# The causal mask of score tiles 0 and 1 moved from ScalarE's copies to products on TensorE

## The chip, the cores and the metric

One Trainium2 chip, one of its cores. The metric is the device time of one execution in microseconds; the kernel is one program, unrolled, that does the whole layer.

## The reference, cut to what matters

A transformer layer on 16 sequences of 512 tokens of width 128: attention, add and layer norm, then an expert FFN, add and layer norm.

```python
q = X @ Wq.T + bq; k = X @ Wk.T + bk; v = X @ Wv.T + bv
scores = einsum('bie,bje->bij', q, k) / sqrt(E)
scores = where(j > i, -inf, scores)          # i: query, j: key
attn = softmax(scores, axis=-2)              # over the queries
x = layernorm(x + attn @ v)
# FFN: two shared blocks, relu squared, and 8 routed experts of width 64 (top 2 of 8 by a gate)
x = layernorm(x + routed(x) + shared(x))
```

The softmax goes over the queries (axis -2), so a row of keys is normalised along the queries, and the mask lets key j see queries i >= j only.

## The kernel before, in words

All work is cut by sequence (`s[0]` to `s[15]`), and in a sequence by tiles of 128 tokens (`NT` = 4). Scores are made with the keys on the partitions: score tile j (`scores(q, j)`) is 128 keys by the queries from 128 j on, so 512, 384, 256 and 128 columns for j = 0 to 3. Only its first 128 columns hold masked places. A tile stands in a bank of PSUM: tiles 0 and 2 in `bank_s[0]`, 1 and 3 in `bank_s[1]` (sequences 0 and 1 have tiles 2 and 3 in `bank_h`).

The mask comes in by one of two ways. In sequences 0 and 1, TensorE makes the scores (L1297) and then adds a product of the identity and a 128 x 128 mask in bf16 (`ident16`, `mask16`; L1299), which adds -1e30 in the masked places. In sequences 2 to 15, ScalarE copies a mask (`mask_wide`, zero from column 128 on) over the whole width of the tile into the bank ahead of the scores (`lay_mask`, L507), and TensorE's score product adds to that (L1303). The copy waits for the exponentials that read the bank last (`exp_done`), and the product for the copy (`mask_laid`).

After a score tile is made, VectorE takes its maximum over the queries (`key_max`, L869) and works out a shift (`key_shift`, L875) with a column that the value product carries (`values` on TensorE, L1286; `keep_values` on VectorE, L864). ScalarE does the exponentials with that shift (`exponentials`, L496). GpSimd scales the values by the sums (`scale_values`, L371), and TensorE multiplies (`attend`, L1314).

Four sequences are in work at a time. The order of the work on each engine is written out by hand: a `step(A, B, C, D)` on each engine, where A is the sequence whose scores are made, B the one whose attention is finished, C and D those in the FFN. For k = 4 to 13 the step stands in a loop; sequences 2, 3, 14 and 15 have it written out with the same calls. The parts of it that the prediction speaks of:

- TensorE: `project(A)` (L1272), `up_block(D, 5)`, `attend(B)`, `down_block(D, 2)`, `down_block(D, 3)` (L1373, f16 products of 128 columns), `up_block(C, 0)` (L1357, f16 products of 512 columns), `values(A, 0)`, `scores(A, 0)`, `up_block(C, 1)`, `down_block(D, 4)` (L1382), `scores(A, 1)`, `values(A, 1)`, `down_block(D, 5)`, `turn_x1(B)` (L1321), `up_block(C, 2)`, `turn_root(C)` (L1341), `scores(A, 2)`, `up_block(C, 3)`, `scores(A, 3)`, `down_block(C, 0)`, `up_block(C, 4)`, `down_block(C, 1)`, `gate_logits(B)` (L1332).
- VectorE, from its wait for score tile 0 on: `key_max(A, 0)`, two short links of the routing, `keep_values(A, 0)`, `key_shift(A, 0)`, `normalise_y(B)` (L925), `key_max(A, 1)`, `keep_values(A, 1)`, `add_experts(D)` (L932, waits for `down_block(D, 5)`), `key_shift(A, 1)`, the statistics of z, `gated(C, 2)` (L852), `key_max` and `key_shift` of tiles 2 and 3, `keep_x1T_low(B)` (L858), on which TensorE's `gate_logits(B)` waits.
- ScalarE: `keep_projection(A)`, `square(D, 5)`, `lay_mask(A, 0)`, `shared_relu(C, 0)` (L552, waits for `up_block(C, 0)`), `square(C, 0)`, `lay_mask(A, 1)`, `shared_relu(C, 1)`, `guess_root(C)` (L523, waits for GpSimd's `routing_weight`, L321), `square(C, 1)`, `exponentials(A, 0)`, `spread_root(C)`, `lay_mask(A, 2)`, `exponentials(A, 1)`, `keep_rootT(C)` (L538; `gated(C, 2)` waits for it), `lay_mask(A, 3)`, and more.

Of the kernel before, what the change touches and what calls it, by code (L numbers as in the profile page):

```python
# [39 lines left out]
def layer_program(nc, X, XT, Wq, Wk, WvT, bq, bk, bv, gateT, gate_bias, up, down, out):  # L40
    SEQ, T, E = X.shape
    NT = T // P
# [10 lines left out]
    with ExitStack() as ctx:  # L53
# [6 lines left out]
        def sem(name):  # L60
            return ctx.enter_context(nc.semaphore(name))
# [103 lines left out]
        mask_laid, wide_set = sem("mask_laid"), sem("wide_set")  # L165
        exp_done, inv_set, o_made = sem("exp_done"), sem("inv_set"), sem("o_made")
# [18 lines left out]
        def after(eng, signal, per, k, n):  # L185

            count = k * per + n
            if not isinstance(count, int) or count > 0:
                eng.wait_ge(signal, count)
# [11 lines left out]
        s = [Seq(k, k % 4, k % 2, k // 2) for k in range(SEQ)]  # L201

        def is_one_of(q, *numbers):

            return isinstance(q.k, int) and q.k in numbers

        def score_bank(q, j):

            return bank_h[j % 2] if j >= 2 and is_one_of(q, 0, 1) else bank_s[j % 2]
# [238 lines left out]
        def _(act):  # L448
# [39 lines left out]
            def keep_projection(q):  # L488
                after(act, w_made, 1, q.k, 1)
                act.activation(wT[:], bank_a[:], ACT.Identity, bias=c_sb[:, 0:1]).then_inc(w_kept, 1)  # L490

            def exponentials(q, j):
                n = T - P * j
                after(act, shift_set, NT, q.k, j + 1)
                after(act, o_made, 1, q.k, 0)
                act.activation(probsT[:, S_AT[j]:S_AT[j] + n], score_bank(q, j)[:, 0:n], ACT.Exp,  # L496
                               bias=shift[:, j:j + 1], accum_out=prob_sum[:, j:j + 1]).then_inc(exp_done, 1)

            def lay_mask(q, j):

                if is_one_of(q, 0, 1):
                    return
                n = T - P * j
                if is_one_of(q, 2) and j == 0:
                    act.wait_ge(wide_set, 2)
                after(act, exp_done, NT, q.k, j - 1 if j >= 2 else j + 1 - NT if is_one_of(q, 2) else j - 1)
                act.copy(score_bank(q, j)[:, 0:n], mask_wide[:, 0:n]).then_inc(mask_laid, 1)  # L507

            def keep_x1T_high(q):
# [10 lines left out]
            def guess_root(q):  # L520

                after(act, weight_set, 1, q.k, 1)
                act.activation(log_weight[:], weight[:], ACT.Ln, bias=weight_floor[:, 0:1]).then_inc(log_set, 1)  # L523
                after(act, log_set, 1, q.k, 1)
                after(act, root_set, 4, q.k, 0)
                act.activation(root_guess[:], log_weight[:], ACT.Exp, scale=-0.5).then_inc(guess_set, 1)
# [22 lines left out]
            def shared_relu(q, b):  # L549
                after(act, h_made, NB, q.k, b + 1)  # L550
                after(act, r2_set, NB, q.k, b - 1)
                act.activation(g_sb[b % 2][:], bank_h[b % 2][:], ACT.Relu).then_inc(relu_set, 1)  # L552

            def square(q, b):

                after_gated(act, q, b)
                after_r2_read(act, q, b - 3)
                if is_split(q, b):
                    i = SPLIT.index(b)
                    act.activation(r2[b % 3][:], g_sb[b % 2][:], ACT.Square)  # L560
                    after(act, down_done, NB, q.k, SPLIT[i - NSLOT] + 1 + (i - NSLOT) // NS * NB)
                    act.activation(r2_parts[i % NSLOT][:, HI], g_sb[b % 2][:], ACT.Square).then_inc(r2_set, 1)  # L562
                else:
                    act.activation(r2[b % 3][:], g_sb[b % 2][:], ACT.Square).then_inc(r2_set, 1)  # L564

            def step(A, B, C, D):
                keep_projection(A)
                square(D, 5)
                lay_mask(A, 0)
                shared_relu(C, 0)  # L570
                square(C, 0)
                lay_mask(A, 1)
                shared_relu(C, 1)
                guess_root(C)
                square(C, 1)
                exponentials(A, 0)
                spread_root(C)
                lay_mask(A, 2)
                exponentials(A, 1)
                keep_rootT(C)  # L580
                lay_mask(A, 3)
                keep_x1T_high(B)
                square(C, 2)
                exponentials(A, 2)
                exponentials(A, 3)
                gate_exponential(B)
                square(C, 3)
                square(C, 4)
                normalise_z(D)
# [15 lines left out]
            exponentials(s[1], 3)  # L605
            gate_exponential(s[0])
            keep_projection(s[2])
            lay_mask(s[2], 0)
            shared_relu(s[0], 0)
            square(s[0], 0)  # L610
            lay_mask(s[2], 1)
            shared_relu(s[0], 1)
            guess_root(s[0])
            square(s[0], 1)
# [12 lines left out]
            square(s[0], 4)  # L627
            keep_projection(s[3])
            square(s[0], 5)
            lay_mask(s[3], 0)  # L630
            shared_relu(s[1], 0)
            square(s[1], 0)
            lay_mask(s[3], 1)
            shared_relu(s[1], 1)
            guess_root(s[1])
            square(s[1], 1)
# [17 lines left out]

            keep_projection(s[SEQ - 2])
            square(s[SEQ - 5], 5)
            lay_mask(s[SEQ - 2], 0)
            shared_relu(s[SEQ - 4], 0)
            square(s[SEQ - 4], 0)
            lay_mask(s[SEQ - 2], 1)  # L660
            shared_relu(s[SEQ - 4], 1)
            guess_root(s[SEQ - 4])
            square(s[SEQ - 4], 1)
# [13 lines left out]
            normalise_z(s[SEQ - 5])  # L677
            keep_projection(s[SEQ - 1])
            square(s[SEQ - 4], 5)
            lay_mask(s[SEQ - 1], 0)  # L680
            shared_relu(s[SEQ - 3], 0)
            square(s[SEQ - 3], 0)
            lay_mask(s[SEQ - 1], 1)
            shared_relu(s[SEQ - 3], 1)
            guess_root(s[SEQ - 3])
            square(s[SEQ - 3], 1)
# [544 lines left out]
        def _(pe):  # L1231
# [58 lines left out]
            def scores(q, j):  # L1290
                n = T - P * j
                if j == 3 and is_one_of(q, 0):
                    pe.wait_ge(setup_kept, 3)
                after(pe, w_kept, 1, q.k, 1)
                if is_one_of(q, 0, 1):
                    after(pe, exp_done, NT, q.k, j + 1 - NT)
                    pe.matmul(score_bank(q, j)[:, 0:n], wT[:, j * P:(j + 1) * P], xT[q.par][:, j * P:T], start=True, stop=False,  # L1297
                              skip_group_check=True)
                    pe.matmul(score_bank(q, j)[:, 0:P], ident16[:], mask16[:], start=False, stop=True,  # L1299
                              skip_group_check=True).then_inc(s_made, 1)  # L1300
                else:
                    after(pe, mask_laid, NT, q.k, j + 1 - 2 * NT)
                    pe.matmul(score_bank(q, j)[:, 0:n], wT[:, j * P:(j + 1) * P], xT[q.par][:, j * P:T], start=False, stop=True,  # L1303
                              skip_group_check=True).then_inc(s_made, 1)

# [293 lines left out]
```

## Time and profile before

| what | us |
|---|---|
| median of 2 runs | 290.01 (289.93 to 290.08) |
| the profiled execution, its own time | 291.3 |
| span of that execution, first to last instruction | 289.4 |
| granted clock of TensorE in it | 0.991 of full speed |

A row of the timeline has the start in us from the span's first instruction, the length in us, the engine, the line, the operation, what it writes and reads with shapes, and how many instructions it stands for; in brackets, idle time of the engine ahead of it of 0.15 us or more, and what ended it. PE is TensorE, PEld its weight loads, DVE VectorE, ACT ScalarE, POOL GpSimd. The length of a matmul row holds the time in which results drain, which the next product covers, so the rows of PE overlap. An f32 product is two instructions.

### The profile page before, as it was taken

The page shows a single profiled execution, that of the slowest core. Times are in us where ns is not written, and L with a number is a line of the kernel's source. Part 1 is how long each engine was busy: PE and PEld are TensorE (multiplying, and loading weights), DVE is VectorE, ACT ScalarE, POOL GpSimd, SP SyncE. Part 2 cuts the span into 40 slices and gives each one's busy share as a digit, 9 for nine tenths or more (in the row PEclk, how much of TensorE's full clock was granted, in tenths as well). Part 3 has the DMA queues.
Part 4 walks back from the last instruction along what each step waited for, and adds up shares of the span by engine and source line. Part 5 has one row for each costly group of instructions (what it writes and reads, how often), then busy time and mean ns, then how long its engine had stood idle before and what let it go on. Part 6 is the DMA issues. An engine that isn't in the chain of part 4 may idle for free.

```text
span 289.4 us, 7261 instructions
## 1 busy us (share of the span) xinstructions
PE 269.4 (93%) x2321; PEld 208.0 (72%) x2321; DVE 241.5 (83%) x892; ACT 230.3 (80%) x560; POOL 161.6 (56%) x285
## 2 busy tenths in 40 slices
PE   8778889999999999999999999999999999998691
PEld 7465657777786877787877868777878778685481
DVE  0768779989899898999999898989999998987734
ACT  3243596998989898989989898989899898987760
POOL 3001354766748384756758484847567583848322
PEclk9979999999999999999999999999999999999998
DMA  4512111012040303021030303030220301010102
GB/s 104 187 39 60 50 29 46 4 33 81 1 111 1 111 0 111 2 66 45 10 103 3 109 2 110 2 107 6 43 68 2 109 6 36 2 36 3 36 1 72
DMA packets 20693, 14.10 MB, mean 49 GB/s; under 512 B 1456, under 2 KB 18352, under 8 KB 20656
## 3 DMA queue, kind: packets, MB, share of 16 engines
q1 hardware_dynamic: 20224, 13.25, 15.8%
q10 hardware_dynamic: 432, 0.39, 0.4%
q8 instruction: 18, 0.29, 0.4%
q14 instruction: 19, 0.16, 0.2%
HBM read 9.45 MB, written 4.19 MB: 47 GB/s over the span
## 4 chain that ended last, share of the span: by engine, by line
PE 75%; DVE 6%; issue 4%; ACT 3%; POOL 3%; POOLq 0%; DVEq 0%; ACTq 0%
PE bank_h L1357 17%; PE bank_y L1373 13%; PE bank_o L1314 12%; PE bank_s L1303 10%; PE bank_y L1382 8%; PE bank_a L1272 4%; PE bank_b L1341 2%; PE bank_a L1286 2%; PE bank_b L1332 2%; PE bank_o L1321 2%; PE bank_b L1286 2%; DVE x L925 1%; DVE neg_max L869 1%; PE bank_a L1382 1%; POOL vn L371 1%
## 5 line engine op out<-in xcount | busy, mean ns | idle before, releaser
L1357 PE MATMUL bank_h<-x1T,up_parts 128*128 128x512 f16 x276 | 74.3, 379 | 0.1
L314 POOL TENSOR_TENSOR r_parts<-r,r_parts 128x512 f16<-128x512 f32 x60 | 69.0, 1161 | 8.1 <-ACT r_parts L562 7.9
L852 DVE SCALAR_TENSOR_TENSOR g_sb<-bank_h,rootT 128x512 f32<-128x512 f32 x60 | 40.8, 681 | 10.8 <-PE bank_h L1357 8.1
L1373 PE MATMUL bank_y<-down_parts,r_parts 128*128 128x128 f16 x720 | 47.7, 219 | 1.1 <-POOL r_parts L314 1.1
L1373 PEld LDWEIGHTS bank_y<-down_parts,r_parts 128*128 128x128 f16 x720 | 44.0, 98 | 6.1 <-POOL r_parts L314 1.8
L1357 PEld LDWEIGHTS bank_h<-x1T,up_parts 128*128 128x128 f16 x276 | 25.8, 98 | 29.1 <-issue 15.4
L1314 PEld LDWEIGHTS bank_o<-vn,probsT 128*128 128x128 f32 x320 | 39.3, 197 | 5.8 <-POOL vn L371 2.6
L496 ACT ACTIVATE probsT<-bank_s,shift 128x512 f32<-128x512 f32 (+3 forms) x60 | 31.2, 522 | 15.0 <-DVE shift L875 13.9
L1314 PE MATMUL bank_o<-vn,probsT 128*128 128x128 f32 x320 | 40.1, 282 | 3.1 <-DVE vn L885 2.1
L1303 PE MATMUL bank_s<-xT,wT 128*128 128x512 f32 (+3 forms) x112 | 40.5, 443 | 0.6 <-ACT bank_s L507 0.6
L560 ACT ACTIVATE r<-g_sb 128x512 f32<-128x512 f32 x60 | 37.4, 623 | 3.2 <-DVE g_sb L852 2.8
L562 ACT ACTIVATE r_parts<-g_sb 128x512 f16<-128x512 f32 x60 | 36.8, 614 | 0.0
L1382 PEld LDWEIGHTS bank_y<-down_unit,r 128*128 128x128 f32 x264 | 33.6, 192 | 2.6
L1382 PE MATMUL bank_y<-down_unit,r 128*128 128x128 f32 x264 | 35.0, 275 | 0.0
L869 DVE TENSOR_REDUCE neg_max<-bank_s 128x1 f32<-128x512 f32 (+3 forms) x60 | 29.5, 491 | 5.0 <-PE bank_s L1303 5.0
L552 ACT ACTIVATE g_sb<-bank_h 128x512 f32<-128x512 f32 x32 | 18.9, 589 | 16.2 <-PE bank_h L1357 16.2
L338 POOL TENSOR_TENSOR var_eps<-mean_var,eps_ln 128x4 f32<-128x4 f32 x16 | 3.2, 199 | 49.0 <-DVE mean_var L905 49.0
L545 ACT ACTIVATE z_out<-z_sb,z_shift,rstd 128x128 f32<-128x128 f32 x60 | 24.6, 482 | 0.0
L507 ACT COPY bank_s<-mask_wide 128x512 f32<-128x512 f32 (+3 forms) x56 | 23.9, 426 | 0.0
L564 ACT ACTIVATE r<-g_sb 128x512 f32<-128x512 f32 x36 | 22.3, 620 | 1.4 <-DVE g_sb L852 0.9
L307 POOL TENSOR_TENSOR diff<-masked 128x256 f32<-128x256 f32 x16 | 9.8, 612 | 23.0 <-DVE masked L823 23.0
L1303 PEld LDWEIGHTS bank_s<-xT,wT 128*128 128x128 f32 x112 | 16.9, 191 | 5.5 <-issue 5.5
(144 smaller groups left out, 502.9 us busy)
## 6 DMA issues: line engine op xcount, KB each, us to landing
x_sb<-X SPq DMA_DIRECT2D x16, 256.0 KB, 3.1
xT<-XT SPq DMA_DIRECT2D x15, 256.0 KB, 3.0
out<-z_out SPq DMA_DIRECT2D x15, 256.0 KB, 2.4
up_sb<-up SPq DMA_DIRECT2D x1, 384.0 KB, 3.5
down_sb<-down SPq DMA_DIRECT2D x1, 384.0 KB, 4.0
xT<-XT ACTq DMA_DIRECT2D x1, 256.0 KB, 3.3
out<-z_out SPq DMA_DIRECT2D x2, 128.0 KB, 1.8
wk_sb<-Wk ACTq DMA_DIRECT2D x1, 64.0 KB, 2.0
```

Of the source, the lines that this page charges most:

```text
L314: pool.tensor_tensor(r2_parts[i % NSLOT][:, LO], r2[b % 3][:], r2_parts[i % NSLOT][:, HI], ALU.subtract)\
L496: act.activation(probsT[:, S_AT[j]:S_AT[j] + n], score_bank(q, j)[:, 0:n], ACT.Exp, bias=shift[:, j:j + 1], accum_out=prob_sum[:, j:j + 1] ...
L545: last = act.activation(z_out[q.par][:, t, :], z_sb[:, t, :], ACT.Identity, bias=z_shift[:, t:t + 1], scale=rstd[1][:, t:t + 1])
L560: act.activation(r2[b % 3][:], g_sb[b % 2][:], ACT.Square)
L562: act.activation(r2_parts[i % NSLOT][:, HI], g_sb[b % 2][:], ACT.Square).then_inc(r2_set, 1)
L852: dve.scalar_tensor_tensor(out=g_sb[b % 2][:], in0=up_bank(q, b)[:], scalar=0.0, in1=rootT[:], op0=ALU.max, op1=ALU.mult).then_inc(g_set, 1)
L869: dve.reduce_max(neg_max[:, j:j + 1], score_bank(q, j)[:, 0:T - P * j], AX.X, negate=True).then_inc(max_set, 1)
L1303: pe.matmul(score_bank(q, j)[:, 0:n], wT[:, j * P:(j + 1) * P], xT[q.par][:, j * P:T], start=False, stop=True, skip_group_check=True).then ...
L1314: last = pe.matmul(bank_o[:, t * E:(t + 1) * E], probsT[:, at:at + P], vn[:, j, :], start=(j == 0), stop=(j == t))
L1357: last = pe.matmul(up_bank(q, b)[:], up_parts[:, w, b], x1T[q.par][:, x], start=(n == 0), stop=(n == 2))
L1373: last = pe.matmul(bank_y[:, t * E:(t + 1) * E], r2_parts[i % NSLOT][:, r, t * P:(t + 1) * P], down_parts[:, w, i], start=(b == 0 and t == ...
L1382: last = pe.matmul(bank[:, t * E:(t + 1) * E], r2[b % 3][:, t * P:(t + 1) * P], down_unit[:, b], start=(b == 0 and (t == 0 or t == 2 and i ...
```

## The change

The masks of tiles 0 and 1 go the way of sequences 0 and 1 in all sequences: the score product, then the product of identity and mask. Their `lay_mask` calls are gone, 28 in all (14 sequences by two), and TensorE has 28 more products. The masks of tiles 2 and 3 stay ScalarE's copies into the bank. `scores(q, 0)` and `scores(q, 1)` now wait for the exponentials that read the bank last, in place of `mask_laid`, which counts two for a sequence from here on. The calls of `lay_mask(., 0)` and `lay_mask(., 1)` are taken out of ScalarE's step and of the written-out sequences 2, 3, 14 and 15 in the same way.

```diff
@@ lay_mask, ScalarE
-                if is_one_of(q, 2) and j == 0:
+                if is_one_of(q, 2) and j == 2:
                     act.wait_ge(wide_set, 2)
-                after(act, exp_done, NT, q.k, j - 1 if j >= 2 else j + 1 - NT if is_one_of(q, 2) else j - 1)
+                after(act, exp_done, NT, q.k, j - 1)
                 act.copy(score_bank(q, j)[:, 0:n], mask_wide[:, 0:n]).then_inc(mask_laid, 1)
@@ step, ScalarE
                 keep_projection(A)
                 square(D, 5)
-                lay_mask(A, 0)
                 shared_relu(C, 0)
                 square(C, 0)
-                lay_mask(A, 1)
                 shared_relu(C, 1)
@@ scores, TensorE
-                if is_one_of(q, 0, 1):
-                    after(pe, exp_done, NT, q.k, j + 1 - NT)
+                if is_one_of(q, 0, 1) or j < 2:
+                    after(pe, exp_done, NT, q.k, j + 1 - NT if is_one_of(q, 0, 1) else j - 1)
                     pe.matmul(score_bank(q, j)[:, 0:n], wT[:, j * P:(j + 1) * P], xT[q.par][:, j * P:T], start=True, stop=False,
                               skip_group_check=True)
                     pe.matmul(score_bank(q, j)[:, 0:P], ident16[:], mask16[:], start=False, stop=True,
                               skip_group_check=True).then_inc(s_made, 1)
                 else:
-                    after(pe, mask_laid, NT, q.k, j + 1 - 2 * NT)
+                    after(pe, mask_laid, NT - 2, q.k, j + 1 - NT - 2)
```

## Rows read from the trace of the kernel before

**Rows 1.** The page, part 1: busy us (share of the span) and instructions of each engine.
```profile
PE 269.4 (93%) x2321; PEld 208.0 (72%) x2321; DVE 241.5 (83%) x892; ACT 230.3 (80%) x560; POOL 161.6 (56%) x285
```

**Rows 2.** Groups by line and shape, ScalarE: count, busy us, mean ns, idle before.
```profile
L507 ACT COPY bank_s<-mask_wide 128x512 f32<-128x512 f32 x14 | 8.2, 582 | 0.0
L507 ACT COPY bank_s<-mask_wide 128x384 f32<-128x384 f32 x14 | 6.6, 471 | 0.0
```

**Rows 3.** Timeline of TensorE, 148 to 182 us, the steady step.
```profile
149.29 0.61 PE L1286 MATMUL bank_b<-wvr,xT 128*128 128x129 f32 x4
149.73 1.06 PE L1382 MATMUL bank_y<-down_unit,r 128*128 128x128 f32 x8
...
153.26 0.46 PE L1303 MATMUL bank_s<-xT,wT 128*128 128x128 f32 x2
153.55 0.83 PE L1373 MATMUL bank_y<-down_parts,r_parts 128*128 128x128 f16 x12
154.22 0.81 PE L1357 MATMUL bank_h<-x1T,up_parts 128*128 128x512 f16 x3
154.87 0.83 PE L1373 MATMUL bank_y<-down_parts,r_parts 128*128 128x128 f16 x12
155.65 0.44 PE L1332 MATMUL bank_b<-gate_parts,x1T 128*128 128x8 f16 x12
...
162.21 1.02 PE L1303 MATMUL bank_s<-xT,wT 128*128 128x512 f32 x2
163.07 0.81 PE L1357 MATMUL bank_h<-x1T,up_parts 128*128 128x512 f16 x3
...
178.17 1.02 PE L1303 MATMUL bank_s<-xT,wT 128*128 128x512 f32 x2
```

**Rows 4.** Timeline of TensorE, 0 to 60 us: sequence 1's mask, sequence 2.
```profile
23.11 0.22 PE L1299 MATMUL bank_s<-mask,ident 128*128 128x128 bf16 x1
23.16 0.66 PE L1286 MATMUL bank_b<-wvr,xT 128*128 128x129 f32 x4
23.67 1.84 PE L1251 MATMUL bank_y<-warm 128*128 128x128 bf16 x30
...
35.52 0.88 PE L1303 MATMUL bank_s<-xT,wT 128*128 128x384 f32 x2 [0.39 <-ACT bank_s L507]
...
38.02 0.66 PE L1321 MATMUL bank_o<-ident,x 128*128 128x128 f32 x4 [1.17 <-DVE x L925]
```

**Rows 5.** Timeline of VectorE, 145 to 156 us, the steady step.
```profile
147.30 0.69 DVE L869 TENSOR_REDUCE neg_max<-bank_s 128x1 f32<-128x512 f32 x1 [0.39 <-PE bank_s L1303]
...
150.42 0.41 DVE L864 TENSOR_TENSOR v_sb<-bank_b,bvr 128x258 f32<-128x258 f32 x1
150.83 0.75 DVE L932 SCALAR_TENSOR_TENSOR z_sb<-bank_y,ffn_unit,x 128x512 f32<-128x512 f32 x1
...
154.83 0.68 DVE L858 TENSOR_TENSOR x1T<-bank_o,x1T 128x512 f16<-128x512 f32 x1
```

**Rows 6.** Timeline, 114 to 122.5 us: VectorE in the one disturbed step.
```profile
116.24 0.43 DVE L864 TENSOR_TENSOR v_sb<-bank_a,bvr 128x258 f32<-128x258 f32 x1 [0.25 <-issue]
...
118.56 0.41 DVE L864 TENSOR_TENSOR v_sb<-bank_b,bvr 128x258 f32<-128x258 f32 x1
...
118.90 0.74 DVE L932 SCALAR_TENSOR_TENSOR z_sb<-bank_y,ffn_unit,x 128x512 f32<-128x512 f32 x1
```

**Rows 7.** Timeline, 150 to 170 us: ScalarE and GpSimd in the steady step.
```profile
151.34 0.37 ACT L507 COPY bank_s<-mask_wide 128x256 f32<-128x256 f32 x1
...
151.79 0.58 ACT L496 ACTIVATE probsT<-bank_s,shift 128x384 f32<-128x384 f32 x1
...
161.96 0.60 ACT L552 ACTIVATE g_sb<-bank_h 128x512 f32<-128x512 f32 x1 [0.87 <-PE bank_h L1357]
...
164.33 0.24 POOL L321 TENSOR_TENSOR weight<-chosen,weight_inv 128x32 f32<-128x32 f32 x1 [0.37 <-DVE weight_inv L845]
...
164.60 0.32 ACT L523 ACTIVATE log_weight<-weight,weight_floor 128x32 f32<-128x32 f32 x1
```

More of the change, by code:

```diff
@@ L607, in _ @@
             keep_projection(s[2])
-            lay_mask(s[2], 0)
             shared_relu(s[0], 0)
             square(s[0], 0)
-            lay_mask(s[2], 1)
             shared_relu(s[0], 1)
@@ L629, in _ @@
             square(s[0], 5)
-            lay_mask(s[3], 0)
             shared_relu(s[1], 0)
             square(s[1], 0)
-            lay_mask(s[3], 1)
             shared_relu(s[1], 1)
@@ L656, in _ @@
             square(s[SEQ - 5], 5)
-            lay_mask(s[SEQ - 2], 0)
             shared_relu(s[SEQ - 4], 0)
             square(s[SEQ - 4], 0)
-            lay_mask(s[SEQ - 2], 1)
             shared_relu(s[SEQ - 4], 1)
@@ L679, in _ @@
             square(s[SEQ - 4], 5)
-            lay_mask(s[SEQ - 1], 0)
             shared_relu(s[SEQ - 3], 0)
             square(s[SEQ - 3], 0)
-            lay_mask(s[SEQ - 1], 1)
             shared_relu(s[SEQ - 3], 1)
```

## The prediction

> **What bounds the kernel now.** I read the busy shares first, then the groups by line, then the timeline of TensorE, of VectorE and of ScalarE over one step, and the start of the program last. TensorE is busy for 269.4 of 289.4 us, VectorE for 241.5, ScalarE for 230.3 [rows 1]. So an edit that takes work from ScalarE and gives work to TensorE starts from the wrong side. But a share is no proof, so the steady step has to be looked at instruction by instruction.
>
> The step repeats every 15.96 us: score tile 0 of one sequence starts at 162.21, that of the next at 178.17 [rows 3]. TensorE's products follow one another almost without a hole, and from the distance of their starts (not from the length, which holds a drain that the next product covers) one reads the price of each: 12 f16 products of 128 columns from 153.55 to 154.22 are 0.056 us each; the four f32 instructions of a value product from 149.29 to 149.73 are 0.11 each; tile 0's scores, 512 columns in f32, take 0.86 (162.21 to 163.07) [rows 3]. Two holes are left in a step. The 12 products that start at 154.87 should be through after 0.67, and the gate's logits start only after 0.78, 0.11 late. The last score tile (153.26 to 153.55) takes 0.29 where two f32 instructions of 0.11 make 0.22, 0.07 too much; 0.18 together [rows 3]. The hole at the logits ends with VectorE's `keep_x1T_low`, which starts at 154.83 and takes 0.68, so it ends at 155.51 [rows 5].
>
> So the step is a relay of two engines. VectorE waits 0.39 us until TensorE has made score tile 0 (maximum at 147.30). From there VectorE is in line until `add_experts` at 150.83. Does that one wait for TensorE? Its distance from the instruction ahead (150.42) is 0.41 [rows 5]. In the one disturbed step, where VectorE had started an instruction 0.25 late for no cause that the profile shows, the same distance is 0.34 (118.56 to 118.90) [rows 6]: there VectorE was the late one. So in the usual step `add_experts` waits some 0.07 for TensorE's `down_block(D, 5)`. Then VectorE runs on without a wait to `keep_x1T_low`, TensorE waits 0.11 for that, and is in line until it makes the next score tile 0. Every nanosecond that TensorE gets between the gate's logits and `down_block(D, 5)` thus lengthens the step by as much, and the holes behind it don't absorb it, since VectorE moves with it.
>
> **What is removed.** 28 copies of ScalarE, 14 of 512 columns at 582 ns and 14 of 384 at 471, 14.8 us of its time [rows 2]. Do they end any wait? In the steady step ScalarE sits idle for 0.87 us behind the copy of tile 0, until TensorE's up product is made (161.96). Behind the copy of tile 1 the relu is in line, but what follows it, `guess_root` at 164.60, waits for GpSimd's routing weight (164.33, 0.24 long) [rows 7], and this hangs on VectorE's relay: what the relu gains is waited for there. Further on, `exponentials(A, 1)` starts at 151.79, where the copy ahead of it (151.34, 0.37 long) had ended at 151.71: it waits 0.08 for VectorE's shift [rows 7], and that shift stands behind `add_experts`. So a ScalarE that is early doesn't make `keep_rootT` or the copies of tiles 2 and 3 earlier. I value the removal at zero in a step. In the first masked sequence (2), TensorE waits 0.39 for the copy of tile 1 at 35.52; but its next wait but one, 1.17 us until 38.02, is for `normalise_y` of VectorE [rows 4], and what is saved at the first is waited for at the second. Zero as well; the bounds are zero and 0.39 saved.
>
> **What is added.** 28 products of the identity and the mask, bf16, 128 columns. The trace has them in sequences 0 and 1. One starts at 23.11 and the next product at 23.16 [rows 4]: 0.05, by starts that are rounded to 0.01, so it may be the 0.056 of the f16 stream, and I take that. Their own weights are loaded under the score product and cost nothing. What comes behind is another matter. Tile 1's mask has the same value product behind it in each step (`values(A, 1)`), so it costs 0.056 + 0.06 = 0.11 to 0.12. Tile 0's mask has `up_block(C, 1)` behind it, whose weights are f16; a stream of f16 products of 128 columns, each with weights of its own, runs at 0.056 a piece [rows 3], so such a load hides behind a product of this length. It costs 0.056. Bounds for what follows tile 0's mask: zero, and 0.06 if it were like the f32 case.
>
> The Trainium skill (TensorE: Matmul & The Clock Gate, LDWEIGHTS) has a load's time go by its columns alone, columns over 1.2 GHz; for 128 columns I work out 107 ns as an estimate from it, for every type. By that the f32 row above is as it should be, but each of the two masks would leave some 50 ns open, 0.21 us a step in place of 0.17 and 2.8 us in all. The f16 stream at 0.056 with a load in each product speaks against that for tile 0's mask. That page's section on weight-path modes has loads of 128 columns that aren't FP32 run faster, and there the trace agrees.
>
> **The waits that move.** `scores(A, 0)` and `scores(A, 1)` wait for the exponentials of tiles 2 and 3 of the sequence before in place of a mask copy. These were read in the step before: the copy of tile 0's mask that stood behind them is long done when the product starts, and ScalarE did it after the exponentials. No cost; what is queued behind such a wait would be all of TensorE. The maxima of tiles 0 and 1 now wait for the mask product too. Tile 0's moves 0.056, which is in the relay; tile 1's has room, as its maximum stands in VectorE's line behind `normalise_y`. The second wait that would be late, the turn of x1, gets 0.11 to 0.17 more room, as TensorE comes later to it. The later tiles 2 and 3 are as they were, with their copies.
>
> **The sum.** 0.056 + 0.056 + 0.06 = 0.17 us for a step, all of it between the logits and `down_block(D, 5)`, so all in the relay. Sequences 3 to 15 are 13 steps; sequence 2's masks lie in the 1.17 us hole. 13 x 0.17 = 2.2 us. The clock doesn't come into it: the granted one is 0.991 of full speed over the span now, and TensorE gets more to do, not less. The profiled execution took 291.3 us for a span of 289.4, so I expect 291.6 as span and 293.5 as its time. The median of the runs is 290.01, 1.3 below the profiled one; profiling adds that, and the difference of 2.2 holds for both: 290.0 + 2.2 = 292.2 us, slower by 0.8%. About 2% is what a measurement of this kernel can tell from no change, so this counts as within.
>
> **Rivals.**
> A, the mask of tile 1 is absorbed. If `add_experts` isn't held by TensorE, the 0.11 of tile 1 fall into the 0.18 us of holes, and only tile 0's 0.056 is left: 13 x 0.056 = 0.7, 290.7 us. For it: the holes are there, and the hold is only 0.07 long, read from two distances. Against: 0.41 against 0.34 is far above the 0.01 to which these starts are rounded. 0.13.
> B, not slower: ScalarE is the releaser in the relay. TensorE's last score tile waits for the copy of tile 3's mask, the root's rows for a copy of ScalarE ahead of it, and VectorE's gated product for that. If ScalarE's own line (and not the shift from VectorE) sets these, then 0.9 us less of copies ahead of them takes both holes away: 0.17 - 0.18 = -0.01 a step, -0.1 us, 289.9; with 0.39 from sequence 2 on top 289.5. It decides from the point at which `exponentials(A, 1)` no longer waits for the shift. Against: it does wait, 0.08 us in each step, and two waits, for the up product and for the routing weight, stand between the removed copies and it. 0.08.
> C, the loads behind both masks stand open: the 0.06 behind tile 0's mask as well, 0.056 + 0.06 for each of the two, 13 x 0.23 = 3.0, 293.0 us. This is where the rule on LDWEIGHTS leads. For it: the f32 row; against it: the f16 stream. 0.10.
> Left: something not seen here, such as a program whose instructions come late more often: the late instruction of the disturbed step was 0.25 late [rows 6], and it would need 14 more of them for 2% (5.8 us, less the 2.2). 0.03.
> My forecast has 0.66.
>
> **How the numbers follow.** The forecast alone goes from 291.8 to 292.6 (0.14 to 0.20 a step); one disturbed step more or less adds 0.25 on each side. A at 290.7 and C at 293.0 are to be held, B is not. So 290.6 to 293.2. Faster by over 2% (below 284.2) has no case: 0.01. Slower by over 2% (above 295.8) has only what is unseen: 0.02. Within 2%: 0.97.
>
> **What would show it.** In the profile after: the mask product's line has 36 instructions in place of 8; ScalarE's copies of 512 and 384 columns are gone and it idles about 1.4 us ahead of the first relu in place of 0.87. The distance of two score tiles 0 is 16.13 us in place of 15.96. Score tile 0 to `up_block(C, 1)` is 0.92 in place of 0.86; the value product behind tile 1's mask keeps 0.51. `add_experts` still stands 0.41 behind the instruction ahead of it, and the hole at the logits is still 0.11: if that hole has closed, A is right. If the step is shorter than 15.96, it is B; if the up product behind the first mask takes 0.70 and not 0.65, C. ScalarE's busy time falls by 11 to 15 us (its instructions overlap by 0.1). The prediction is wrong if the step grows by less than 0.10 or by more than 0.25.

## The result, and the profile after

| | before | after |
|---|---|---|
| median of the runs taken with the result | 291.07 us (18 runs, 289.46 to 293.89) | 294.11 us (19 runs, 291.58 to 296.54) |
| ratio of undisturbed runs | | 1.009 (1.0059 to 1.0122) |
| fastest run | 289.46 | 291.58 |
| span of the profiled execution | 289.4 | 291.2 |

The change makes the kernel slower, by 0.9% on the ratio, 2.6 us on 290. The forecast was 2.2 us or 0.8%, which lies in the interval of the ratio; the fastest runs differ by 2.1. But the forecast time of 292.2 us and its range of 290.6 to 293.2 miss the median of 294.11: the same kernel before had a median of 290.01 in two runs and of 291.07 in eighteen. (The ratio leaves out one disturbed run on each side, and the means of the others, 291.17 and 293.81, give 1.009 as well; the medians lie 3.0 apart with or without that run.) The times of one kernel lie in clusters up to 1.5 us apart (under "The runs' own spread"), so a median jumps by as much.

The page of the changed kernel, part 1, for [rows 1]:

```profile
PE 272.0 (93%) x2349; PEld 209.5 (72%) x2349; DVE 241.6 (83%) x892; ACT 220.0 (76%) x532; POOL 161.6 (55%) x285
```

TensorE has its 28 products more and 2.6 us more of work, ScalarE 28 instructions and 10.3 us less, just outside the forecast 11 to 15. The span follows TensorE. Its timeline in the steady step, to be read against [rows 3]:

```profile
155.64 0.83 PE L1363 MATMUL bank_y<-down_parts,r_parts 128*128 128x128 f16 x12
156.42 0.44 PE L1322 MATMUL bank_b<-gate_parts,x1T 128*128 128x8 f16 x12
...
162.97 1.02 PE L1287 MATMUL bank_s<-xT,wT 128*128 128x512 f32 x2
163.83 0.22 PE L1289 MATMUL bank_s<-mask,ident 128*128 128x128 bf16 x1
163.89 0.81 PE L1347 MATMUL bank_h<-x1T,up_parts 128*128 128x512 f16 x3
164.54 1.05 PE L1372 MATMUL bank_y<-down_unit,r 128*128 128x128 f32 x8
...
166.07 0.22 PE L1289 MATMUL bank_s<-mask,ident 128*128 128x128 bf16 x1
166.13 0.66 PE L1276 MATMUL bank_b<-wvr,xT 128*128 128x129 f32 x4
166.63 1.06 PE L1372 MATMUL bank_y<-down_unit,r 128*128 128x128 f32 x8
...
179.11 1.02 PE L1287 MATMUL bank_s<-xT,wT 128*128 128x512 f32 x2
```

The step is 179.11 - 162.97 = 16.14 us, 0.17 to 0.18 above the 15.96 of before (16.13 was forecast). Tile 0's mask: 163.83 to 163.89, and the up product behind it keeps its 0.65. Tile 1's: 166.07 to 166.13, and the value product behind it takes 0.50 in place of 0.44. The hole at the logits is what it was: 0.78 from 155.64 to 156.42, 0.11 over the 0.67 of the twelve products. So the terms of the sum for a step stand as they were forecast, one by one.

VectorE in the same step, for [rows 5], then ScalarE, for [rows 7]:

```profile
151.07 0.41 DVE L854 TENSOR_TENSOR v_sb<-bank_b,bvr 128x258 f32<-128x258 f32 x1
151.59 0.75 DVE L922 SCALAR_TENSOR_TENSOR z_sb<-bank_y,ffn_unit,x 128x512 f32<-128x512 f32 x1
```
```profile
162.73 0.60 ACT L552 ACTIVATE g_sb<-bank_h 128x512 f32<-128x512 f32 x1 [1.35 <-PE bank_h L1347]
```

ScalarE's relief is idle time, as forecast: 1.35 us ahead of the relu in place of 0.87. But `add_experts` now stands 0.52 behind the instruction ahead of it, where the forecast said it would keep its 0.41. That is a reading that the forecast worked out wrongly even for its own theory: its maximum of tile 0 comes 0.056 later and the last down product 0.17, so the distance had to grow by 0.11.

### The profile page after: what moved, and what is told of

Its sections match the earlier page's. It is cut to its first block, busy times and chain, and to the rows that moved or that the text cites. A ratio compares the mean times of both kernels' runs of the same rounds, so it can differ in the third digit from the quotient of the medians.

```text
span 291.2 us, 7289 instructions
## 1 busy us (share of the span) xinstructions
PE 272.0 (93%) x2349; PEld 209.5 (72%) x2349; DVE 241.6 (83%) x892; ACT 220.0 (76%) x532; POOL 161.6 (55%) x285
## 4 chain that ended last, share of the span: by engine, by line
PE 79%; DVE 4%; issue 3%; POOL 3%; ACT 3%; POOLq 0%; DVEq 0%; ACTq 0%
PE bank_h L1347 18%; PE bank_y L1363 13%; PE bank_o L1304 12%; PE bank_y L1372 9%; PE bank_s L1287 7%; PE bank_a L1262 4%; PE bank_s L1293 3%; PE bank_b L1331 2%; PE bank_b L1276 2%; PE bank_o L1311 2%; PE bank_a L1276 2%; PE bank_b L1322 2%; PE bank_a L1372 1%; POOL vn L371 1%; PE bank_s L1347 1%
## 5 line engine op out<-in xcount | busy, mean ns | idle before, releaser
L1287 PE MATMUL bank_s<-xT,wT 128*128 128x512 f32 (+1 forms) x64 | 29.3, 541 | 0.0
L865 DVE TENSOR_SCALAR shift<-neg_max,v_sb 128x1 f32<-128x1 f32 x64 | 17.3, 271 | 2.9
L371 POOL TENSOR_TENSOR vn<-v_sb,prob_inv 128x512 f32<-128x512 f32 x15 | 15.6, 1039 | 5.7 <-DVE prob_inv L870 4.4
```

## The experiments

All steps below are read as the distance of two projections in the middle of the timeline of TensorE, 15.97 us for the kernel before and 16.13 for the change. They repeat to 0.01 us, also in executions whose whole times lie 3 us apart: 15.96 to 15.97 in the run without masks (289.62 us) and in the kernel before with idle products added (293.03 us). "Before" beside a run is the kernel before on the same chip in the same rounds.

### One mask at a time

```diff
 def scores(q, j):
-    if is_one_of(q, 0, 1):
+    if is_one_of(q, 0, 1) or j in ON_PE:      # ON_PE = (0,) in one run, (1,) in the other
```

`lay_mask` returns for the same j, and `mask_laid` counts three for a sequence.

> Only tile 0's mask is a product on TensorE; tile 1's stays ScalarE's copy. Step now 15.97 us before, 16.13 with the whole change. Relay theory (TensorE from the gate's logits to the last down product, then VectorE): the mask product costs its 0.056, the f16 weights behind it are hidden, so the step is 16.02 to 16.03 us and the time 13 x 0.056 = 0.7 us above before (ratio 1.0025). Rival (weights behind this mask stand open too): 0.11, step 16.08, 1.5 us. Rival (the cost comes from tile 0's later maximum and more than the product's own length): step above 16.08.

> Only tile 1's mask is a product on TensorE; tile 0's stays ScalarE's copy. Relay theory: 0.056 for the product and 0.055 for the f32 weights behind it, all ahead of the last down product, so the step is 16.08 us, 1.4 us above before (ratio 1.005). Rival (absorbed by the holes behind, as VectorE and not TensorE sets the step there): step 15.97 to 15.99, no difference.

Tile 0 alone, then tile 1 alone, timeline of TensorE, the step from one score tile 0 to the next:

```profile
161.61 1.02 PE L1297 MATMUL bank_s<-xT,wT 128*128 128x512 f32 x2
162.47 0.22 PE L1299 MATMUL bank_s<-mask,ident 128*128 128x128 bf16 x1
162.53 0.81 PE L1357 MATMUL bank_h<-x1T,up_parts 128*128 128x512 f16 x3
...
177.64 1.02 PE L1297 MATMUL bank_s<-xT,wT 128*128 128x512 f32 x2
```
```profile
162.58 1.02 PE L1303 MATMUL bank_s<-xT,wT 128*128 128x512 f32 x2
...
178.66 1.02 PE L1303 MATMUL bank_s<-xT,wT 128*128 128x512 f32 x2
```

16.03 and 16.08 between these rows, 16.02 and 16.08 between projections: 0.05 to 0.06 for tile 0's mask and 0.11 for tile 1's, and the two add up to the 0.17 of the change. Rivals A (absorbed) and C (both loads open) fall. By the clock on the wall, tile 0 gave 291.91 against 292.36 us, ratio 1.0002 (0.9969 to 1.0036), which holds neither 0.7 us nor nothing apart; tile 1 gave 294.13, ratio 1.0056 (1.0018 to 1.0094), in line with 1.005.

### The removal alone

This kernel leaves the masks of tiles 0 and 1 out altogether in sequences 2 to 15.

```diff
-                    pe.matmul(..., ident16[:], mask16[:], start=False, stop=True, ...).then_inc(s_made, 1)
+                    if is_one_of(q, 0, 1): pe.matmul(..., ident16[:], mask16[:], ...)   # ON_PE = (0, 1)
```

> The mask of tiles 0 and 1 of sequences 2 to 15 is left out altogether: no copy on ScalarE, no product on TensorE (their masked places are not masked). This is the removal alone. Relay theory: ScalarE's relief is worth nothing in a step, which stays at 15.97; the time is that of before, at best 0.4 us less from sequence 2. Rival (ScalarE's copies hold something back, and the change gains there what it loses on TensorE): step 15.93 or less, 0.5 us or more below before.

```profile
154.21 1.10 PE L1272 MATMUL bank_a<-xT,m_sb 128*128 128x512 f32 x2
...
170.17 1.10 PE L1272 MATMUL bank_a<-xT,m_sb 128*128 128x512 f32 x2
```

15.96: taking the two copies of a step from ScalarE is worth nothing. The time was 291.36 us, ratio 0.9970 (0.9932 to 1.0009), no difference that can be told. Rival B falls with this.

### The same products, behind the last down product

Two runs put mask products where the theory had VectorE as the engine that sets the end: on top of the copies, and in place of them.

```diff
+                    if j in (2, 3):           # first run: added; the copies of all tiles stay
+                        made = pe.matmul(score_bank(q, j)[:, 0:P], ident16[:], mask16[:], start=False, stop=True)
...
+    ON_PE = (2, 3)                            # second run: tiles 2 and 3 on TensorE, 0 and 1 copies
```

> The kernel before, with a mask product on TensorE added behind the scores of tiles 2 and 3 of sequences 2 to 15, on top of ScalarE's copy (the mask is added twice, which changes no result that matters). It gives TensorE as many products as the change does, but behind the last down product, where the relay theory has VectorE as the engine that sets the end: 2 x 0.056 fall into the holes of TensorE ahead of tile 3 and of the gate's logits (0.2 together), the step stays at 15.97 to 15.99 and the hole at the logits shrinks. Rival (TensorE is the bound throughout, every product counts): step 16.08, 1.4 us above before.

> The mirror of the change: the masks of tiles 2 and 3 as products on TensorE, those of tiles 0 and 1 stay ScalarE's copies. As many products as the change adds and as many copies fewer on ScalarE. Relay theory: the products stand behind the last down product, in TensorE's holes, so the step stays at 15.97 and the time is that of before. Rival (TensorE's sum is the bound): step 16.08, 1.4 us more. Rival (ScalarE's copy of tile 3 holds TensorE and that matters): step below 15.95.

TensorE in the run with both:

```profile
153.89 0.22 PE L1306 MATMUL bank_s<-mask,ident 128*128 128x128 bf16 x1
...
154.86 0.22 PE L1306 MATMUL bank_s<-mask,ident 128*128 128x128 bf16 x1
...
156.23 0.83 PE L1377 MATMUL bank_y<-down_parts,r_parts 128*128 128x128 f16 x12
156.96 0.44 PE L1336 MATMUL bank_b<-gate_parts,x1T 128*128 128x8 f16 x12
157.26 1.10 PE L1272 MATMUL bank_a<-xT,m_sb 128*128 128x512 f32 x2
...
173.23 1.10 PE L1272 MATMUL bank_a<-xT,m_sb 128*128 128x512 f32 x2
```

15.97. Two products more in each step, and the step doesn't know of them; the hole at the logits has shrunk from 0.11 to 0.06 (156.23 to 156.96 is 0.73). The second run has 15.97 too, and 291.39 us against 291.50, ratio 1.0001 (0.9966 to 1.0037); the first 292.70, ratio 1.0011 (0.9976 to 1.0046). So TensorE's sum isn't the bound: where a product stands decides whether it costs anything. And the mirror of the change is free where the change costs 0.17 a step. (0.06 of that 0.17 is the f32 product behind tile 1's mask. In the mirror f16 products stand behind both masks, so its share would be 0.11, and that is free.)

### Where TensorE hands over

The forecast had it at `down_block(D, 5)`. If so, an earlier last down product must shorten the step.

```diff
 # TensorE's step                          # VectorE's step
-    values(A, 1)                          -    keep_values(A, 1)
     down_block(D, 5)                           add_experts(D)
+    values(A, 1)                          +    keep_values(A, 1)
```

> The kernel before, with the value product of tiles 2 and 3 put behind the last down product on TensorE, and VectorE's keeping of its result behind the adding of the experts. Relay theory: the last down product is made 0.44 us earlier, so VectorE no longer waits for it (0.07 to 0.09 a step), and the step falls from 15.97 to 15.88 to 15.90: 1 us less. Rival (TensorE's sum is the bound): step unchanged at 15.97. Risk: the turn of the roots waits for VectorE's keeping of the values, and the step gets longer.

```profile
155.86 1.10 PE L1272 MATMUL bank_a<-xT,m_sb 128*128 128x512 f32 x2
...
171.81 1.10 PE L1272 MATMUL bank_a<-xT,m_sb 128*128 128x512 f32 x2
```

15.95 to 15.96, not 15.88 to 15.90: a miss. The wait of `add_experts` is gone (it starts 0.47 behind the maximum ahead of it, in line), and 0.01 is gained. The time was 291.26 us against 291.50, ratio 0.9982 (0.9951 to 1.0014). The same exchange in the changed kernel:

> The changed kernel with the same exchange as in the run before last (value product behind the last down product, keeping behind the adding). Relay theory: tile 1's mask and the weights behind it leave the part of the step that TensorE sets up to the last down product or get room there, so only tile 0's 0.056 is left, less the 0.08 that VectorE no longer waits: the step is 15.94 to 15.97 in place of 16.13, and the time that of before. Rival (TensorE's sum is the bound): step stays at 16.1 or more.

A miss again: the step stays at 16.12, the median is 294.35 us, ratio 1.0112 (1.0062 to 1.0162). The 0.11 of tile 1's mask counts, though `add_experts` waits for the last down product by only 0.07. In the mirror the exchange changed no more:

> The mirror (masks of tiles 2 and 3 on TensorE, 0 and 1 as copies) with the exchange. Relay theory: the step is that of the exchange alone plus what no longer fits in the holes, which the exchange has narrowed by 0.08 to some 0.12: 15.88 to 15.92, 0.7 to 1.2 us below before. Rival: TensorE's sum without holes is some 15.75 + 0.11 = 15.86 and other waits come up, so the step is 15.97 or more and nothing is gained over before.

It has a step of 15.96, 291.88 us, ratio 0.9977 (0.9939 to 1.0014).

What stands between the last down product, which doesn't hand over, and the mask of tile 2, which costs nothing? The turn of x1, an up product, the turn of the roots. So one turn of x1 was made twice.

```diff
                 for t in range(NT):
                     last = pe.transpose(bank_o[:, t * P:(t + 1) * P], x1[q.ring][:, t, :], ident[:])
+                if not is_one_of(q, 0, 1):
+                    last = pe.transpose(bank_o[:, t * P:(t + 1) * P], x1[q.ring][:, t, :], ident[:])
```

> The kernel before, with the last of the four turns of x1 made twice in sequences 2 to 15 (the same result again, an f32 transpose of 0.11 us). It stands behind the last down product and ahead of the turn of the roots. The exchange of the two products left the step at 15.96, so the place up to which TensorE sets the step is in question. Theory as predicted (up to the last down product): absorbed by the holes behind, step 15.97. New theory (up to the turn of the roots, by way of ScalarE's keeping of it and VectorE's gated product): the step is 16.08, 1.4 us more.

```profile
155.31 1.10 PE L1272 MATMUL bank_a<-xT,m_sb 128*128 128x512 f32 x2
...
171.38 1.10 PE L1272 MATMUL bank_a<-xT,m_sb 128*128 128x512 f32 x2
```

16.07, and 292.70 us against 291.57, ratio 1.0050 (1.0017 to 1.0082). A product of 0.11 behind the last down product and ahead of the turn of the roots costs 0.10. The rows between show the way it takes, TensorE, ScalarE, VectorE:

```profile
151.07 0.60 PE L1343 MATMUL bank_b<-ident,root_wide 128*128 128x128 f32 x4
151.71 0.58 ACT L538 COPY rootT<-bank_b 128x512 f32<-128x512 f32 x1
152.43 0.69 DVE L852 SCALAR_TENSOR_TENSOR g_sb<-bank_h,rootT 128x512 f32<-128x512 f32 x1 [0.15 <-ACT rootT L538]
```

The turn of the roots ends at 151.67, ScalarE keeps them 0.04 later, and VectorE's gated product waits for that. TensorE hands over at the turn of the roots. In the kernel before, the same place is nearly a tie:

```profile
151.71 0.60 PE L1341 MATMUL bank_b<-ident,root_wide 128*128 128x128 f32 x4
...
152.27 0.19 ACT L496 ACTIVATION_READ_ACCUMULATOR probsT<-bank_s,shift 128x1 f32 x1
152.36 0.58 ACT L538 COPY rootT<-bank_b 128x512 f32<-128x512 f32 x1
...
152.64 0.38 DVE L905 BATCH_NORM_AGGREGATE mean_var<-stats 128x2 f32<-128x6 f32 x4
153.07 0.69 DVE L852 SCALAR_TENSOR_TENSOR g_sb<-bank_h,rootT 128x512 f32<-128x512 f32 x1
```

The turn ends at 152.31, 0.05 ahead of `keep_rootT`. But ScalarE is in line too: `keep_rootT` stands 0.09 behind the last instruction of `exponentials(A, 1)`, which had waited for VectorE's shift, and that shift stands behind `add_experts`. So the last down product reaches `keep_rootT` as well, within some 0.01 of the turn of the roots. That is why the exchange, which takes only one of the two away, gains 0.01. Two runs then asked who carries it on: ScalarE's `keep_rootT`, or VectorE's own line up to `gated(C, 2)`, which reads the roots.

```diff
 # first run, ScalarE                      # second run, VectorE, statistics of z
+    lay_mask(A, 3)                             last = dve.bn_aggr(mean_var[n][:, t, :], stats[n][:, t, :])
     keep_rootT(C)                         +    if n == 1:
-    lay_mask(A, 3)                        +        last = dve.bn_aggr(spare[:, k % 2, :], stats[n][:, t, :])
```

> The kernel before, with ScalarE's copy of tile 3's mask put ahead of the keeping of the turned roots, so that the roots are kept about 0.2 us later. If ScalarE's keeping of the roots stands in the relay: step 16.12 to 16.17. If VectorE's own line sets the start of its gated product and the roots have 0.05 room or less behind it: nearly the same, 16.1. Rival (the relay goes from TensorE's last down product straight into VectorE and the roots have room): 15.97.

> The kernel before, with one more short instruction of VectorE (an aggregation of 0.066 us) in the statistics of z, between the adding of the experts and the gated product that reads the turned roots. If VectorE's own line is the one that sets the end: step 16.03. If it is tied with the path by way of the roots within some 0.03: 16.00 to 16.03. If only the roots' path counts and VectorE has room: 15.97.

The first, ScalarE and VectorE, and its step on TensorE:

```profile
154.43 0.27 ACT L507 COPY bank_s<-mask_wide 128x128 f32<-128x128 f32 x1
154.63 0.58 ACT L538 COPY rootT<-bank_b 128x512 f32<-128x512 f32 x1
```
```profile
154.57 0.38 DVE L905 BATCH_NORM_AGGREGATE mean_var<-stats 128x2 f32<-128x6 f32 x4
155.34 0.69 DVE L852 SCALAR_TENSOR_TENSOR g_sb<-bank_h,rootT 128x512 f32<-128x512 f32 x1 [0.39 <-PE bank_h L1357]
```
```profile
158.22 1.10 PE L1272 MATMUL bank_a<-xT,m_sb 128*128 128x512 f32 x2
...
174.53 1.10 PE L1272 MATMUL bank_a<-xT,m_sb 128*128 128x512 f32 x2
```

16.31, 0.14 to 0.19 more than the 16.12 to 16.17 expected: the copy has to wait for the exponential that reads its bank to be done (154.43 against 154.20 + 0.19 = 154.39), which it did under the cover of `keep_rootT` in the kernel before. `keep_rootT` starts 0.43 behind 154.20 and not 0.09, and the 0.34 is what the step gains. VectorE stands idle ahead of `gated(C, 2)`, which starts 0.13 after the roots are kept (154.63 + 0.58 = 155.21). (The row puts that wait down to TensorE's up product, since that came last of those whose record it could match; the product was made by 153.80. Here a releaser that was only inferred misleads.)

The second, VectorE and the step:

```profile
153.16 0.38 DVE L906 BATCH_NORM_AGGREGATE mean_var<-stats 128x2 f32<-128x6 f32 x4
153.46 0.15 DVE L908 BATCH_NORM_AGGREGATE spare<-stats 128x2 f32<-128x6 f32 x1
153.59 0.69 DVE L853 SCALAR_TENSOR_TENSOR g_sb<-bank_h,rootT 128x512 f32<-128x512 f32 x1
```
```profile
156.48 1.10 PE L1275 MATMUL bank_a<-xT,m_sb 128*128 128x512 f32 x2
...
172.44 1.10 PE L1275 MATMUL bank_a<-xT,m_sb 128*128 128x512 f32 x2
```

15.96: VectorE's own line from `add_experts` to the gated product has room for an instruction more. The relay runs from TensorE's turn of the roots through ScalarE's keeping of them into VectorE's gated product, and from there through `keep_x1T_low` to the logits. Each was one execution (297.29 and 293.94 us), which says nothing of their times beyond the steps.

The last run of this row shortens both paths: the exchange, and two of the four turns of x1 put behind the turn of the roots.

```diff
-    turn_x1(B)
+    turn_x1(B, (0, 1))
     up_block(C, 2)
     turn_root(C)
+    turn_x1(B, (2, 3))
```

> The exchange (value product of tiles 2 and 3 behind the last down product, adding of the experts ahead of the keeping), and besides two of the four turns of x1 put behind the turn of the roots, so that both paths are shortened: VectorE's line by 0.08 to 0.09, the path by way of the roots by up to 0.16. Two paths, tied: the step falls to 15.88 to 15.90 and the time by 1 us (ratio 0.9965). Rival (only the roots' path): 15.81 to 15.84. Rival (TensorE's sum with its own waits is the bound): 15.96.

```profile
155.04 1.10 PE L1272 MATMUL bank_a<-xT,m_sb 128*128 128x512 f32 x2
...
170.96 1.10 PE L1272 MATMUL bank_a<-xT,m_sb 128*128 128x512 f32 x2
```

15.92: shorter than before by 0.05, where 0.07 to 0.09 was expected. The likely third path is in the trace: `up_block(C, 2)` starts at 149.98 and keeps TensorE for 0.65, but the turn of the roots starts only at 150.76. It writes the bank that VectorE's `keep_values(A, 1)` reads, which the exchange has put later and which ended at 150.62, 0.14 before. No run took that away, so it isn't shown. The time was 291.19 us against 291.46, ratio 0.9990 (0.9951 to 1.0028): 0.05 in 13 steps is 0.6 us, which the time could not tell from nothing.

### The runs' own spread

The forecast missed its range by its base, so the spread was looked at as well. In the profiled execution of the kernel before, the timeline of TensorE and its windows show this in the start:

```profile
17.08 3.95 PE L1314 MATMUL bank_o<-vn,probsT 128*128 128x128 f32 x20 [2.06 <-DVE vn L885]
```
```profile
18.00:21.00 3.00, 3.00 (x16) 3.00 (x15) 1.00 (x4) 0.00 (x0) 0.00 (x0) 0.50 0.03 5
```

The columns are the stretch, its length, the busy time (and instructions) of TensorE, its weight loads, VectorE, ScalarE, GpSimd, then the granted clock, the share of the DMA engines and GB/s. From 18 to 21 us the granted clock is 0.50, the lower of TensorE's two levels, 1.2 GHz, after an idle time of 2.06 us that ended at 17.08. The first attention takes 3.95 us; at full clock it takes 2.50 (the last rows below). The profile of the changed kernel has its stretch in another place (0.79 over 25 to 33 us), that of the run with tile 0's mask alone had none in the start, and that of the run with tile 1's mask alone had a second one near the end:

```profile
277.00:281.00 4.00, 4.00 (x18) 2.87 (x17) 1.29 (x2) 1.85 (x3) 0.80 (x3) 0.57 0.00 0
```

The Trainium skill (TensorE: Matmul & The Clock Gate, HAM oscillation — how this bites in real kernels) has a wait for data ahead of a burst of products send the array back to half clock. This profile agrees as far as it goes, a wait of 2.06 us and then the lower level; but behind the same wait the first attention kept its 2.50 in five of the fifteen profiled executions that have it. The wait was filled with idle products, in both kernels.

```diff
+            keep_warm(32)
             turn_largest()
...
-            keep_warm(10)
+            keep_warm(42)
             attend(s[0])
```

> The kernel before with 64 more idle products (128 columns, bf16) in two waits of the start: 32 ahead of the turn of the largest weights, 32 ahead of the first attention. The profile of before has a stretch of 3.4 us at half the clock from 17.9 us on, behind a wait of 2.1 us. If such stretches in the start come from TensorE's idle time ahead of them and make the spread of the runs (289.5 to 294 us), this kernel has a smaller spread and a median 1 us or more below before. If they don't depend on it, the two medians and spreads are the same.

> The changed kernel with the same 64 idle products. If the stretches at half the clock come from idle time in the start, this one is 2.2 us above the run before it and closer to before than the change is (ratio 1.003 to 1.005); if they don't, the ratio is that of the change, 1.0075. Its step is 16.13 either way.

> The changed kernel as it is, on one chip and in the same rounds with the others. From the step (16.13 for 15.97, 13 times, with the first step on top) 2.2 us, ratio 1.0075. If the change made stretches at half the clock more frequent, the ratio is above 1.010 again.

The start of the kernel before with them, timeline of TensorE:

```profile
17.45 2.50 PE L1314 MATMUL bank_o<-vn,probsT 128*128 128x128 f32 x20 [0.27 <-DVE vn L885]
...
28.96 3.68 PE L1314 MATMUL bank_o<-vn,probsT 128*128 128x128 f32 x20 [0.69 <-POOL vn L371]
```

The first attention now has its 2.50, but the second, which took 2.50 before (30.04 in its timeline), takes 3.68. It would be easy to say that the filling moved the stretch. But the changed kernel, without it, has the same picture:

```profile
17.00 2.50 PE L1304 MATMUL bank_o<-vn,probsT 128*128 128x128 f32 x20 [2.06 <-DVE vn L875]
...
28.51 3.74 PE L1304 MATMUL bank_o<-vn,probsT 128*128 128x128 f32 x20 [0.69 <-POOL vn L371]
```

So the place changes from execution to execution anyway. The median with the idle products was 292.26 us against 291.57, ratio 1.0011 (0.9979 to 1.0043), so the expected gain of 1 us fell. The times were closer together, 291.0 to 293.1 in 12 runs where 35 of before had 289.6 to 294.4; so few runs don't settle that. The changed kernel with them had 293.39 us, ratio 1.0052 (1.0021 to 1.0083): 1.1 above the run with them before the change and not 2.2, another miss, and at the edge of the 1.003 to 1.005 expected. The changed kernel as it is had 294.57, ratio 1.0073 (1.0034 to 1.0113), against 1.0075 expected.

What makes the spread can be read from the span and the granted clock that every execution left, 115 of the kernel before and 32 of the changed one:

| granted clock | before: executions, median span | changed kernel: executions, median span |
|---|---|---|
| 0.996 to 0.998 | 15, 288.0 us | none |
| 0.990 to 0.992 | 40, 289.5 | 9, 291.2 |
| 0.984 to 0.987 | 33, 290.7 | 17, 292.8 |
| 0.979 to 0.981 | 19, 292.0 | 3, 294.7 |

The span goes with the granted clock, in clusters 1.2 to 1.5 us apart, and one stretch at the lower level costs 1.45 us (3.95 less 2.50). So executions of one kernel differ by how much of TensorE's work falls into such stretches. At the same granted clock the change costs 1.7 us (second line) and 2.1 (third); the steps make it 2.1. The mean granted clock is 0.988 before and 0.987 after, so the change doesn't make the stretches much more frequent; but 15 executions of before had next to none and no execution of the changed kernel did. What decides how many an execution gets stays open. The changed kernel with the idle products had 0.990 or more in all 12 executions, against 12 of 32 without; in the kernel before the same products did nothing of the kind (5 of 12, against 58 of 115).

## Why the prediction was right in its difference and wrong in its time

- **The base.** The step that failed for the time is the base of the addition 290.0 + 2.2. The 290.01 was the median of two runs near the lower edge (289.46 to 293.89 in eighteen); in the five comparisons the same kernel had medians of 291.07 to 292.36. A third execution stood beside the two, the profiled one with 291.3, and the forecast set its 1.3 us aside with "profiling adds that". It doesn't: in fourteen sets of runs the profiled execution was below the median of its set nine times, and between 1.7 us below and 0.8 above. The 1.3 were the kernel's own spread. The range took in the bounds of the edit's costs and left the base without any. With 291.07 the same sum gives 293.3; the 0.8 that the measured median lies above that is less than one cluster of the spread, and isn't traced further.
- **The price of the masks.** Right: 0.056 for tile 0 (measured 0.05 to 0.06), 0.11 for tile 1 (0.11), 0.17 for both (0.17). The rows of sequences 0 and 1 had shown it. Tile 0's mask hides the f16 weights behind it, tile 1's doesn't hide the f32 ones.
- **The removal at zero.** Right, in the run without any mask: the step stayed.
- **That holes don't absorb it.** The result was right and the reason was not. The forecast said that `add_experts` waits for `down_block(D, 5)` and VectorE carries the step from there. The wait was real, but taking it away gained 0.01, and VectorE's own line behind it had room for an instruction more. The path that counts goes through TensorE's turn of the roots, ScalarE's `keep_rootT` and VectorE's `gated(C, 2)`. The last down product gets there only by way of the shift and ScalarE's `exponentials(A, 1)`, which end at the same `keep_rootT` 0.01 apart. Both masks stand ahead of either point, so the wrong hand-over gave the same sum, and that was luck. It gave other forecasts for the exchange, and all three runs with it failed those.
- **How it was missed.** In [rows 6] the distance of 0.34 against 0.41 proved a wait, and a wait isn't yet a path. The instruction to ask was the next one on VectorE that waits for somebody else: `gated(C, 2)`. In the kernel before its input was kept at 152.36 + 0.58 = 152.94, and VectorE's line was through at 152.64 + 0.38 = 153.02, so the two inputs were ready 0.08 apart, and I took VectorE's line as gapless. The run with one instruction more there shows that its end could be later without harm.
- **The first masked sequence.** Sequence 2's masks at no cost, and nothing saved: right. From the second attention to the fourth projection, with sequence 2's scores between, the timeline of TensorE has 13.73 us in the kernel before (30.04 to 43.77), in the second profile of the changed kernel (29.70 to 43.43) and in the run without any mask (28.29 to 42.02). None of the three has the lower clock there.
- **The sum in the span.** 291.2 against 291.6. 0.29 us of the 0.4 lie ahead of the fourth projection (43.48 in place of 43.77): the first attention starts 0.08 earlier, and the stretch at the lower clock cost 1.24 in place of 1.45. The rest is mainly the one disturbed step, in which VectorE starts late for no cause that is shown. It takes 16.37 in place of 16.33, so the masks cost 0.04 there and not 0.17. That TensorE's products find room where VectorE is late by itself fits, but was not tested.

## What to carry to other kernels

Two engines with 93% and 83% busy can pass the end to one another within a step; then the place of an added instruction decides what it costs: two mask products cost 0.17 us a step ahead of the turn of the roots and nothing behind it. To find the place, follow the path to the next instruction that waits for another engine, and test it with one instruction more on either side: a wait that is seen is not yet a path. And a forecast of a time needs a range for its base, which two runs don't give; an execution that doesn't fit them is part of that range, not something to explain away.

## What the runs showed of the hardware that was not expected

- A short product exposes the weights of an f32 product behind it and not those of an f16 one: behind the same 0.056 us mask product the f32 value product took 0.50 to 0.51 in place of 0.44, the f16 up product its 0.65. The change of type alone isn't the cause: the turn of the roots, f32 behind f16 products of 512 columns, keeps its 0.44 (151.71 to 152.15 in the kernel before), while the projection, f32 behind products of 8 columns, takes 0.95 (155.95 to 156.90) where tile 0's scores, as wide, take 0.86. The profile has a load of 128 columns at 0.098 us in f16 and at 0.14 to 0.20 in f32. No run varied the load by itself, so that it is the load is argued from these rows.
- The step repeats to 0.01 us between executions whose whole times lie 3 us apart. For an edit in a steady loop the profile's step is a far finer measure than the time: 0.06 us a step could be read in one execution, while the times of 12 runs against 35 couldn't tell 0.7 us from none.
- The spread of a kernel on one core goes with TensorE's granted clock: a span of 288.0 us at 0.997, 289.5 at 0.991, 292.0 at 0.980. Filling the idle time of 2.06 us ahead of the first attention with products didn't bring the median down; in the profiled execution a stretch at 1.2 GHz stood 12 us further on, where executions without the filling have it too.
